# First-layer weights loaded from ScalarE's DMA queue instead of SyncE's, in a four-layer graph network on eight cores

### What does this kernel compute?

```python
def _L0_gnn_ref(x, adj, W):
    deg = jnp.sum(adj, axis=-1, keepdims=True)
    agg = jnp.einsum('bij,bjf->bif', adj, x) / jnp.maximum(deg, EPS)
    cat = jnp.concatenate([x, agg], axis=2)
    out = jnp.einsum('bnf,of->bno', cat, W)
    return jax.nn.relu(out)
...
x = _layernorm(x + _L0_gnn_ref(x, adj, L0_gnn_W), axis=-1)
x = _layernorm(x + _L1_gnn_ref(x, adj, nodemask, L1_gnn_Wqk, L1_gnn_Wv), axis=-1)
x = _layernorm(x + _L2_gnn_ref(x, adj, ...), axis=-1)
x = _layernorm(x + _L3_gnn_ref(x, adj, ...), axis=-1)
return x
```

### What was edited?

Both transfers of the first layer's weights leave SyncE's list. ScalarE issues them, wb first, as its first two instructions. Their semaphores, sizes, sources and destinations are the same.

```diff
 SP_ORDER = """
-    load_adjT:0 load_xT:0 load_wb:0 load_wa:0 load_adj:0 load_xT:1 load_vectors:0 load_xT:2 ...
+    load_adjT:0 load_xT:0 load_adj:0 load_xT:1 load_vectors:0 load_xT:2 ...
...
         LOADED = {task: sem(f"{task}_done") for task, _ in in_order(SP_ORDER) if task in ONCE}
+        LOADED.update({task: sem(f"{task}_done") for task in ("load_wa", "load_wb")})
...
-                load_wa=load("load_wa", "wa_in", (wa_in, w0[:, 0:FC])), load_wb=load("load_wb", "wb_in", (wb_in, w0[:, FC:2 * FC])),
...
         @block.scalar
         def _(act):
+            act.dma_start(wb_in, w0[:, FC:2 * FC]).then_inc(LOADED["load_wb"], 16)
+            act.dma_start(wa_in, w0[:, 0:FC]).then_inc(LOADED["load_wa"], 16)
+
```

More of the change, by code:

```diff
@@ L128 @@
 SP_ORDER = """
[L129 to L135, removed]
+    load_adjT:0 load_xT:0 load_adj:0 load_xT:1 load_vectors:0 load_xT:2 load_masks:0 load_xT:3 load_ab:0 load_masks:1
+    load_adjT:1 load_adjT:2 load_adjT:3 load_adjT:4 load_wv:0 load_two:0 load_adj:1 load_adj:2 load_x:0 load_xT:4 load_xT:5
+    load_xT:6 load_x:1 load_masks:2 load_adj:3 load_xT:7 load_adj:4 load_g:0 load_bias:0 load_adjT:5 load_adjT:6
+    load_adj_c:0 load_adj_c:1 load_masks:3 load_adjT:7 load_adj:5 load_b2:0 load_b1:0 load_x:2 load_w1:0 load_x:3
+    load_masks:4 load_adj:6 load_masks:5 load_adj:7 load_x:4 load_x:5 load_w2:0 load_wk:0 load_masks:6 load_x:6 load_x:7
+    load_masks:7 load_adj_c:2 load_adj_c:3 load_adj_c:4 store:0 load_adj_c:5 load_adj_c:6 store:1 load_adj_c:7 store:2
+    store:3 store:4 store:5 store:6 store_b:7 store_a:7"""
 UNIT_SPLIT = """
```

### What did one profiled run look like?

One profiled execution on the slowest core, in us unless ns is written; L12 is line 12 of the kernel. 1 busy time (PEld: TensorE's weight loads), 2 busy tenths in 40 slices (PEclk: granted clock), 3 DMA queues, 4 the chain that ended last, 5 costly groups with the idle time before them and its releaser, 6 DMA issues.

```text
span 206.6 us, 4810 instructions; the slowest of 8 cores (206.1 to 206.6 us)
## 1 busy us (share of the span) xinstructions
PE 195.9 (95%) x1525; PEld 188.6 (91%) x1525; DVE 160.4 (78%) x527; ACT 146.4 (71%) x322; POOL 146.9 (71%) x260
## 2 busy tenths in 40 slices
PE   8899899999999999999999999999999999999940
PEld 8799899999999979999899889999999999999930
DVE  1654777686485799985999789986599995998993
ACT  5679889999983898756874874584539977757522
POOL 5396999999999988098684911287957594765783
PEclk9999999999999999999999999999999999999996
DMA  4899986567100000000000000001000023011004
GB/s 130 233 285 255 290 237 191 150 180 199 51 29 2 2 3 0 0 3 0 2 2 3 0 0 3 2 16 40 0 3 0 0 93 89 27 56 51 30 24 152
DMA packets 10261, 14.62 MB, mean 71 GB/s; under 512 B 1398, under 2 KB 5884, under 8 KB 10236
## 3 DMA queue, kind: packets, MB, share of 16 engines
q1 hardware_dynamic: 10236, 14.31, 23.7%
HBM read 12.21 MB, written 2.10 MB: 69 GB/s over the span
## 4 chain that ended last, share of the span: by engine, by line
PE 81%; DMA 5%; DVE 5%; SPq 4%; POOL 2%; issue 1%; POOLq 0%
PE bank L818 22%; PE bank L819 21%; PE bank L820 21%; DMA adj_in<-in_nodes_t 5%; PE bank L939 4%; PE bank L980 3%; PE bank L838 3%; PE bank L999 3%; SPq L614 2%; SPq L562 1%; PE bank L970 1%; PE bank L1049 1%; PE bank L848 1%; SPq L558 1%; POOL units_middle L766 1%
## 5 line engine op out<-in xcount | busy, mean ns | idle before, releaser
L818 PE MATMUL bank<-w_hi,units_split 128*128 128x256 f32 (+1 forms) x160 | 50.3, 314 | 1.6 <-DVE w_lo L1332 0.9
L819 PE MATMUL bank<-w_lo,units_split 128*128 128x256 f32 (+1 forms) x160 | 48.7, 305 | 0.0
L820 PE MATMUL bank<-w_hi,units_split 128*128 128x256 f32 (+1 forms) x160 | 48.7, 304 | 0.0
L818 PEld LDWEIGHTS bank<-w_hi,units_split 128*128 128x128 f32 x160 | 30.2, 189 | 3.0 <-DVE w_lo L1332 1.1
L820 PEld LDWEIGHTS bank<-w_hi,units_split 128*128 128x128 f32 x160 | 30.1, 188 | 1.4
L819 PEld LDWEIGHTS bank<-w_lo,units_split 128*128 128x128 f32 x160 | 30.2, 188 | 1.0
L742 POOL TENSOR_TENSOR rstd<-variance_eps,minus_half 128x2 f32<-128x2 f32 x39 | 27.3, 700 | 3.1
L1160 ACT ACTIVATE units_middle<-units_middle,offset,rstd 128x256 f32<-128x256 f32 x48 | 26.0, 592 | 4.3 <-POOL offset L745 4.1
L1370 DVE TENSOR_TENSOR units_split<-bank,units_split 128x512 fp32r<-128x512 f32 x32 | 21.5, 681 | 5.3 <-ACT units_split L1150 5.2
L1385 DVE BATCH_NORM_STATS2 stats<-units_middle 128x6 f32<-128x256 f32 x48 | 17.4, 410 | 4.1 <-POOL units_middle L766 4.1
L818 PE MATMUL bank<-wk_hi,units_split 128*128 128x256 f32 x64 | 18.4, 288 | 0.0
(11 more groups left out here) (180 smaller groups left out, 669.6 us busy)
## 6 DMA issues: line engine op xcount, KB each, us to landing
xT_in<-in_nodes_t SPq DMA_DIRECT2D x8, 256.0 KB, 8.2
x_in<-in_nodes SPq DMA_DIRECT2D x8, 256.0 KB, 3.5
out<-y_out SPq DMA_DIRECT2D x7, 256.0 KB, 2.0
adjT_in<-in_nodes_t SPq DMA_DIRECT2D x8, 128.0 KB, 7.0
adj_in<-in_nodes_t SPq DMA_DIRECT2D x8, 128.0 KB, 8.6
masks_in<-in_nodes SPq DMA_DIRECT2D x8, 128.0 KB, 5.6
adj_c<-in_nodes_t SPq DMA_DIRECT2D x8, 128.0 KB, 3.2
units_wide<-in_w SPq DMA_DIRECT2D x2, 512.0 KB, 4.4
```

Source lines behind the costliest of these rows:

```text
L818: pe.matmul(dst, rows[0], columns[0], start=start, stop=False)
L819: pe.matmul(dst, rows[0], columns[1], start=False, stop=False)
L820: return pe.matmul(dst, rows[1], columns[0], start=False, stop=stop)
```

### How fast was the old version?

| | |
|---|---|
| time, median of 3 (all) | 208.31 us (208.18, 208.31, 227.67) |
| profiled execution, span of the slowest core | 206.6 us (the cores: 206.1 to 206.6 us) |
| busy: PE / DVE / ACT / POOL | 195.9 / 160.4 / 146.4 / 146.9 us |
| granted TensorE clock, mean of each core | 0.985 to 0.990 |
| DMA, 0 to 10 / 10 to 20 / 20 to 30 us | 181 / 263 / 275 GB/s |
| PE busy, 10 to 20 / 20 to 30 / 30 to 40 us | 10.00 / 9.33 / 10.00 us |

### What did the forecast say?

The prediction took TensorE to bound the kernel from 8.36 us on. 208.3 us less 0.5 for the gap at 25.44 us plus 0.1 for later adjT and xT gave 207.9 us, range 207.1 to 209.1.

### What happened to the run time?

Slower: a run takes 1.4% more time than it did.

The changed kernel takes 211.8 us and the kernel before 209.5 us, each the median of six executions. In two of the six, with and without the change, and in some runs of the experiments, cores of one or both dies worked at a lower clock and the time was 228 to 231 us; the ratios and their intervals leave these out, and without them the medians here are 211.7 and 208.6 us. The ratio is 1.014, 95% interval 1.0105 to 1.0174. Predicted were 207.9 us, with a range of 207.1 to 209.1. The profiled execution took 211.78 us, with spans of 207.9 to 210.0 us (before: 206.1 to 206.6 us).

The account below looks back on a forecast made before the run.

Parts of the forecast that it names:

- TensorE bounds the kernel: From 8.36 us on TensorE was the limit, 81% of the chain of waits, with only two idle gaps until 60 us.
- the weights were not what this product waited for: The 0.94 us gap before the first product with the weights was not held by their transfer; 8.36 us should stay.
- the race of the weights with adjT and xT: At the start, 512 KB beside the first pair's loads may land adjT 0.3 to 0.5 us later; counted 0 to 0.2 us.
- ScalarE's 0.62 us of slack: ScalarE's idle time before it copies the first mixer product was to absorb most of adjT's delay.
- the earlier stream of loads: Loads after the two issues leave SyncE go out 0.90 us earlier; the awaited adjacency transfer should come 0.5 to 0.9 us earlier.
- TensorE's idle gap of 0.67 us at 25.44 us: Hangs on GpSimd's work after a late adjacency transfer; earlier loads were to close most of it, 0.5 us in the sum.
- the way to the other side: Strongest slower case: adjT and xT 1.2 us or more late, first product 0.6 to 0.8 us later, ending at 208.9 us.
- the time of the two issues ahead of the table load on ScalarE: About 0.9 us added at ScalarE's start, which it can take, as it then waits 1.26 us for adjT.

### Why was the prediction wrong?

The main cause of the slowdown: in the changed kernel the 512 KB of the first layer's weights are in flight beside adjT and xT of the first pair, so these land 1.8 and 2.5 us later (medians of eight cores: 3.4 to 5.2 us, 5.9 to 8.4 us). ScalarE must round adjT and then xT before it comes to wb, the half of the weights that the first product with the weights uses; so this product starts 2.1 us later, TensorE has hardly another gap up to 60 us to make it up in, and die 0, whose clock did not fall, ends 2.0 us later (206.1 to 208.1 us). On the four cores of die 1 TensorE's clock fell to half for some 3 us, which cost another 1.25 us.

With the weights merely put first in SyncE's own list, and no second queue, the kernel was as slow (ratio to before 1.013, from two runs, product at 11.1 us instead of 9.1); with the other half of the weights, wa, alone on ScalarE's queue it had about half of the delay (1.0085, product at 9.9 us); with only a transfer of 15 KB on that queue none (0.998, product at 9.0 us).

Point by point:

- That TensorE bounds the kernel from its first product with the weights on, and that the weights were not what this product waited for: right. In both kernels ScalarE rounds wb without a wait for its transfer on all eight cores.
- That the race of the weights with adjT and xT costs little: **this is the step that failed.** The forecast named the race, gave adjT 0.3 to 0.5 us for it, had no term of its own for xT, and counted 0 to 0.2 us in the sum; measured were 1.8 us for adjT, 2.5 us for xT and 2.1 us for the product. At the forecast's own 250 to 340 GB/s, 0.3 to 0.5 us is the time of only 75 to 170 KB; all 512 KB take 1.5 to 2.1 us at that rate, which is about what adjT lost. The bytes bear this out: until adjT was there, a core had moved 0.32 MB before and 0.72 MB with the change, with wa alone on the second queue 0.56 MB (medians, from the windows of the eight cores). Nor do the transfers follow one another: until xT was there, a core of the changed kernel had moved 1.37 MB, though adjT, xT and both weights are 0.92 MB together, so part of later transfers had been moved by then too. The rate fell as well at the start, on core 4 from 161 and 280 GB/s between 1.5 and 3.5 us before the change to 100 and 159 GB/s with it:

```profile
1.50:2.50 1.00, 1.00 (x7) 1.00 (x6) 0.00 (x0) 0.85 (x1) 0.64 (x5) 1.00 0.36 100
2.50:3.50 1.00, 1.00 (x7) 1.00 (x7) 0.00 (x0) 0.43 (x1) 0.44 (x3) 1.00 0.79 159
```

  (columns: window, sum, busy of PE, PEld, DVE, ACT and POOL, clock, DMA share, GB/s.) That is not what holds adjT up everywhere, as on cores 0, 3 and 6 the engines moved more bytes in these 2 us than before, and adjT was later there too.
- That ScalarE's 0.62 us of slack, its idle time ahead of the copy of the mixer product, would absorb most of it: wrong, for that slack was read on one core, and a lucky one. On core 4 xT is rounded at 4.79 us without a wait; on cores 0, 3, 5 and 6 of the same execution it is rounded at 6.2 to 6.9 us, after 1.06 to 1.60 us of waiting for its transfer. On these cores xT was already what the first product hung on (it starts 2.85 to 2.86 us behind the rounding of xT), and any delay of it went straight into the time.
- That the earlier stream of loads closes TensorE's idle gap of 0.67 us at 25.44 us, for 0.5 us: wrong twice. SyncE issued the first adj 0.94 us earlier, but that start was gone by 10.54 us, where core 4 issues adj of pairs 1 and 2 in both kernels, as several single issues took 0.7 to 1.1 us instead of 0.4 to 0.5. And the gap was core 4's alone: no other core's TensorE idles between 16 and 30 us in the kernel before, and core 6 ended as late as core 4 (206.6 us), so closing it could not make the kernel 0.5 us faster. The Trainium skill says, in "DMA: Bandwidth & Descriptors", section "Issuing engines are not separate DMA queues", that transfers issued by different engines run on the same 16 DMA engines and interleave, and that issuing from several saves only the sequencer's time to issue. The trace agrees: with 512 KB on ScalarE's queue SyncE's xT came 2.5 us later, and of the issue time that was saved, 0.90 us, nothing was left 10 us on.
- That the way to the other side ends at 208.9 us, with adjT and xT held up by 1.2 us or more and the product by 0.6 to 0.8 us: the right mechanism, again too small, and without the clock. On cores 4 to 7 TensorE idled 2.09 to 2.88 us ahead of the product and then worked for some 3 us at 1.2 GHz (core 4: from 12.7 to 16.1 us), and a later group of products came 15.94 to 15.98 us behind the first instead of 14.7: 1.25 us. In the four executions of the changed kernel that enter its ratio, 17 of 32 cores had a mean clock of 0.983 or less, and they took 209.1 to 210.0 us; the other 15 took 205.8 to 208.3 us (they may have begun earlier too, so not all of the difference is the clock's). The slowest core, which is the metric, was each time one of the 17. With 24 in place of 12 matmuls on zeros ahead of the product, the 1.25 us were lost on one core of the profiled execution instead of four, and the kernel took 210.8 us instead of 211.8.
- That the time of the two issues ahead of the table load on ScalarE costs nothing: right. The load ended at 2.93 us, and ScalarE then still waited 2.05 us for adjT.

What stays open: why the engines of core 4 moved less at first with both queues filled, why adjT was also some 0.5 us later with 15 KB alone on the second queue, and on which cores the clock falls, as it stayed at 2.4 GHz after 2.35 us of idle TensorE on core 1 and fell after 2.09 us on core 6. With the weights issued on ScalarE's queue only behind its rounding of adjT, adjT and xT were early again and the kernel was slower still (1.022), as wb then was rounded only at 9.8 to 10.95 us; so the order in which adjT, xT and wb are issued, and what is issued beside them, makes the start, and not which queue is free.

### What carries over to other kernels?

At a start where all transfers are issued at once, count all bytes that are issued before the last transfer that the first product needs has landed, on whichever queue; moving one transfer to an idle queue is a change of order, and can move the others back. Read the slack of every core before it is spent: here four of eight cores had none where the core on the page had 0.62 us. And price an idle stretch of TensorE with what may follow it: on four of eight cores an idle stretch of 2.1 to 2.9 us was followed by some 3 us at half the clock, which cost another 1.25 us.

### What did the runs show of the hardware that I had not expected?

- A single DMA issue on SyncE took 0.37 to 0.48 us in the first 6 us of the kernel before on core 4, and 0.43 to 1.08 us between 3 and 7 us with 512 KB on ScalarE's queue; with everything on SyncE's queue and the weights first, one took 1.03 us too (core 0, at 5.42 us). The saved issue time was consumed by the time of the next issues.
- Transfers of 256 KB issued within the first 4 us took several us to land: wb 6.6 to 7.4 us when it was issued at 3.1 to 4.0 us, and xT, issued at 1.15 us, 6.9 to 7.9 us in the changed kernel and at most 5.7 us before.
